# Projections in 64-row halves over two phases, and inverse denominators repeated by DMA: attention and channel mix on one core

**Trace summary.** One profiled execution on the slowest core, in us unless ns is written; L12 is line 12 of the kernel. 1 busy time (PEld: TensorE's weight loads), 2 busy tenths in 40 slices (PEclk: granted clock), 3 DMA queues, 4 the chain that ended last, 5 costly groups with the idle time before them and its releaser, 6 DMA issues. The chain is left out here.

```text
span 1653.6 us, 38154 instructions
## 1 busy us (share of the span) xinstructions
PE 1588.0 (96%) x12672; PEld 1053.3 (64%) x12672; DVE 1422.2 (86%) x5170; ACT 1102.6 (67%) x1480; POOL 1095.9 (66%) x1577
## 2 busy tenths in 40 slices
PE   4899999999999999999999999999999999999985
PEld 4566666666666666666666666666666666666643
DVE  6888888898888898888898888899888889888872
ACT  3466776666777666677676677666677666677643
POOL 6467676667776767767766767666767666777531
PEclk9899999999999999999999999999999999999987
DMA  5323344432344433344442344443334443234411
GB/s 147 81 67 80 96 112 118 117 79 74 92 111 118 118 90 76 79 114 115 118 100 77 80 105 112 118 112 78 79 93 112 118 118 79 77 90 111 105 28 40
DMA packets 92675, 158.53 MB, mean 96 GB/s; under 512 B 30016, under 2 KB 62912, under 8 KB 92480
## 3 DMA queue, kind: packets, MB, share of 16 engines
q1 hardware_dynamic: 92480, 156.10, 38.4%
HBM read 18.61 MB, written 16.78 MB: 21 GB/s over the span
## 5 line engine op out<-in xcount | busy, mean ns | idle before, releaser
L606 DVE CUSTOM_DVE_ANT_0 top<-top,causal 128x512 f32<-128x512 f32 (+3 forms) x2048 | 950.7, 522 | 175.2 <-PE top L688 171.7
L508 ACT ACTIVATE probs<-score 128x1024 f32<-128x1024 f32 x640 | 657.1, 1027 | 223.1 <-PE score L705 199.6
L414 POOL TENSOR_SCALAR_AFFINE_SELECT probs<-probs 128x256 f32<-128x256 f32 (+1 forms) x896 | 453.4, 520 | 493.6 <-ACT probs L508 486.9
L688 PE MATMUL top<-k_stack,q_stack 63*128 63x512 f32 (+3 forms) x2048 | 390.0, 376 | 16.8 <-DVE maxes L606 12.9
L688 PEld LDWEIGHTS top<-k_stack,q_stack 63*128 63x128 f32 x2048 | 203.8, 185 | 239.9 <-issue 116.2
L728 PE MATMUL attn<-probs,v_ones 128*17 128x512 f32 (+3 forms) x4096 | 330.0, 440 | 0.9 <-POOL probs L414 0.9
L705 PE MATMUL score<-q_stack,k_stack 64*128 64x512 f32 (+3 forms) x2048 | 313.7, 323 | 5.4 <-ACT probs L508 5.4
L606 DVE DVE_READ_ACCUMULATOR2_ANT maxes<- 128x1 f32 x2048 | 293.0, 143 | 0.0
L705 PEld LDWEIGHTS score<-q_stack,k_stack 64*128 64x128 f32 x2048 | 203.3, 187 | 14.5 <-ACT probs L508 6.0
L728 PEld LDWEIGHTS attn<-probs,v_ones 128*17 128x17 f32 x4096 | 92.9, 97 | 91.4 <-issue 55.0
L656 PE MATMUL bank<-w_o,mix_k 128*128 128x256 f32 x768 | 109.1, 293 | 16.9 <-DVE mix_k L565 16.9
(11 more groups left out here) (76 smaller groups left out, 1924.4 us busy)
## 6 DMA issues: line engine op xcount, KB each, us to landing
q_stack<-split_a SPq DMA_DIRECT2D x192, 256.0 KB, 4.4
k_stack<-split_b SPq DMA_DIRECT2D x192, 256.0 KB, 4.9
x_in<-x SPq DMA_DIRECT2D x32, 512.0 KB, 3.9
o_c<-o_cols SPq DMA_DIRECT2D x256, 64.0 KB, 2.8
out<-total SPq DMA_DIRECT2D x32, 512.0 KB, 3.0
q_stack<-shifts SPq DMA_DIRECT2D x512, 2.0 KB
dens<-o_cols SPq DMA_DIRECT2D x128, 8.0 KB
o_inv<-dens SPq DMA_DIRECT2D x64, 16.0 KB
```

What stands on the lines that cost most here:

```text
L414: ins = nc.gpsimd.affine_select(out=view, in_=view, compare_op=ALU.is_ge, fill=0.0, base=0, pattern=[[0, view.shape[1]], [1, P]], channel_ ...
L508: nc.scalar.activation(probs[:, (NS * b + j) % NPB, :, :], score[:, :, :], ACT.Exp).then_inc(exp_done, 1)
L606: ins = nc.vector.tensor_tensor_reduce(out=part, in0=part, in1=causal[:, SEQ - keys:SEQ], scale=1.0, scalar=LOWEST, op0=ALU.add, op1=ALU.m ...
L688: ins = nc.tensor.matmul(top[u][:, at:at + keys], qs[rows_of, at_pair, tile * P:(tile + 1) * P], ks[rows_of, at_pair, 0:keys], start=True, ...
```

**Starting point.**

| what | value |
|---|---|
| median of 3 runs | 1658.68 us (1658.15 to 1659.18) |
| profiled execution, its own time | 1655.52 us |
| span of the profile | 1653.6 us |
| mean granted TensorE clock | 0.986 |
| TensorE matmul (PE) busy | 1588.0 us, 96% |
| VectorE (DVE) busy | 1422.2 us, 86% |
| ScalarE (ACT) busy | 1102.6 us, 67% |
| GpSimd (POOL) busy | 1095.9 us, 66% |
| DMA queue, share of 16 engines | 38.4% |

**Reference program.**

```
xn = layernorm(x)
q, k, v = einsum(xn, q_w), einsum(xn, k_w), einsum(xn, v_w)          # 16 heads x 16
attn = softmax(where(causal, q k^T / 4, -inf)) v                      # per head
o    = einsum('hdv,bhsv->bsd', o_w, attn)
prev = xn shifted by one token
xr, xk = mu_r*xn + (1-mu_r)*prev, mu_k*xn + (1-mu_k)*prev
mix  = sigmoid(xr W_r) * (square(relu(xk W_k)) W_v)
out  = x + o + mix
```

**Change tried.** Every projection except the two transposes is cut into a product over input rows 0 to 63 and one over rows 64 to 127 of each chunk. An entry of TensorE's table now names two tiles: the lower half of the first is begun, and the upper half of the second, begun in an earlier entry, is finished; their matmuls alternate in program order. Two entries hold one half alone, so a turn has 15 such entries where it had 14 projections. The work of the other engines is laid into other steps, and the banks are dealt out anew. The transposed input is copied to `x_cols` by one pass, and its rounded part is taken from there by a pass of its own (`hi_x`). The inverse denominators are written to device memory and read back from there, each row 16 times, into all 128 rows of `o_inv`; VectorE's shuffle and the clearing of `o_inv` go.

```diff
     PE_WORK = {
-        0: [("v", 0, 1)],
-        2: [("v", 1, 1)],
-        4: [("kf", 0, 1)],
-        5: [("kf", 1, 1)],
-        7: [("r", 0, 1)],
-        8: [("xT", 0, 2), ("xT", 1, 2)],
-        9: [("r", 1, 1)],
-        10: [("wv", 0, 1)],
-        12: [("wv", 1, 1)],
-        13: [("q", 0, 2)],
-        14: [("q", 1, 2)],
-        15: [("op", 0, -1)],
-        17: [("op", 1, -1)],
-        18: [("k", 0, 2)],
-        19: [("k", 1, 2)],
+        0: [(("v", 0, 1), ("k", 1, 1))],
+        2: [(("v", 1, 1), ("v", 0, 1))],
+        3: [(("kf", 0, 1), ("v", 1, 1))],
+        4: [(("kf", 1, 1), ("kf", 0, 1))],
+        5: [(None, ("kf", 1, 1))],
+        7: [(("r", 0, 1), None)],
+        8: [(("xT", 0, 2), ("xT", 0, 2)), (("xT", 1, 2), ("xT", 1, 2))],
+        9: [(("r", 1, 1), ("r", 0, 1))],
+        10: [(("wv", 0, 1), ("r", 1, 1))],
+        12: [(("wv", 1, 1), ("wv", 0, 1))],
+        13: [(("op", 0, -1), ("wv", 1, 1))],
+        14: [(("op", 1, -1), ("op", 0, -1))],
+        15: [(("q", 0, 2), ("op", 1, -1))],
+        17: [(("q", 1, 2), ("q", 0, 2))],
+        18: [(("k", 0, 2), ("q", 1, 2))],
+        19: [(("k", 1, 2), ("k", 0, 2))],
     }
...
     ACT_WORK = {
...
-        10: [("r", 1, 1), ("xT", 0, 2)],
-        11: [("xT", 1, 2)],
-        12: [("copy", 1, 0)],
-        13: [("hi_o", 0, -1), ("hi_o", 1, -1)],
...
+        9: [("xT", 0, 2), ("xT", 1, 2)],
+        10: [("r", 0, 1)],
+        11: [("r", 1, 1), ("hi_o", 0, -1)],
+        12: [("copy", 1, 0), ("hi_o", 1, -1)],
+        13: [("hi_x", 0, 2), ("hi_x", 1, 2)],
...
     DVE_WORK = {
...
-        6: [("recip", 0, -1)],
-        9: [("turned", 3, 0), ("spread", 0, -1)],
+        5: [("recip", 0, -1)],
+        9: [("turned", 3, 0)],
         10: [("mult", 0, -1)],
...
-            def move_inverses(p):
+            def spread_inverses(p):
                 sp.wait_ge(inv_ready, p + 1)
-                if early(p, 1):
-                    sp.wait_ge(o_inv_cleared, 1)
+                wait(sp, o_inv_in, 32 * p)
+                sp.dma_start(inv_rows[:, :], dens[:, :]).then_inc(inv_rows_in, 16)
+                sp.wait_ge(inv_rows_in, 16 * (p + 1))
                 wait(sp, o_scaled, CH * p)
                 for c in range(CH):
-                    sp.dma_start(o_inv[0::DH, c, :], dens[HALF * c:HALF * (c + 1), :]).then_inc(o_inv_in, 16)
+                    sp.dma_start(o_inv[:, c, :], inv_rows[8 * c:8 * c + 8, :].unsqueeze(1).to_broadcast([8, DH, SEQ])
+                                 ).then_inc(o_inv_in, 16)
...
-                if kind == "spread":
-
-                    dve.wait_ge(o_inv_in, 32 * (p + 1))
-                    nc.vector.stream_shuffle(o_inv[:, :, :].rearrange("p c k -> p (c k)"),
-                                             o_inv[:, :, :].rearrange("p c k -> p (c k)"),
-                                             [0] * DH + [DH] * DH).then_inc(o_inv_spread, 1)
...
+            def half(slot, b, u):
...
+                dst, rows_of = bank[bank_of[kind, m]], slice(HALF * u, HALF * (u + 1))
+                if kind in ("q", "k"):
+                    return columns(dst, m, xs, weight[kind], rows_of)
...
+            def halves(begun, finished, b):
+
+                lower, upper = half(begun, b, 0), half(finished, b, 1)
+
+                if upper:
+                    pe.wait_ge(halved[finished[0], finished[1]], b + finished[2] + 1)
+                for at, u, n in sorted([(n / len(lower), 0, n) for n in range(len(lower))] +
+                                       [(n / len(upper), 1, n) for n in range(len(upper))]):
+                    dst, lhs, rhs = (lower, upper)[u][n]
+                    ins = nc.tensor.matmul(dst, lhs, rhs, start=(u == 0 and n == 0), stop=(u == 1 and n == len(upper) - 1),
+                                           skip_group_check=True)
+                    if u == 0 and n == len(lower) - 1:
+                        ins.then_inc(halved[begun[0], begun[1]], 1)
+                    if u == 1 and n == len(upper) - 1:
+                        ins.then_inc(filled[finished[0], finished[1]], 1)
```

More of the change, by code:

```diff
@@ L101, in attention_and_channel_mix @@
-        12: [("copy", 1, 0)],
-        13: [("hi_o", 0, -1), ("hi_o", 1, -1)],
-        14: [("q", 0, 2)],
-        15: [("q", 1, 2)],
+        0: [("k", 0, 1)],
+        1: [("k", 1, 1)],
+        2: [("copy", 3, -1)],
+        3: [("v", 0, 1)],
+        4: [("v", 1, 1), ("hi_r", 0, 1)],
+        5: [("kf", 0, 1), ("hi_r", 1, 1)],
+        6: [("kf", 1, 1)],
+        7: [("copy", 0, 0), ("square", 0, 1)],
+        8: [("square", 1, 1)],
+        9: [("xT", 0, 2), ("xT", 1, 2)],
+        10: [("r", 0, 1)],
@@ L105, in attention_and_channel_mix @@
+        11: [("r", 1, 1), ("hi_o", 0, -1)],
+        12: [("copy", 1, 0), ("hi_o", 1, -1)],
+        13: [("hi_x", 0, 2), ("hi_x", 1, 2)],
+        16: [("hi_k", 0, 2)],
         17: [("copy", 2, 0)],
-        18: [("hi_k", 0, 2)],
-        19: [("k", 0, 2), ("hi_k", 1, 2)],
+        18: [("q", 0, 2), ("hi_k", 1, 2)],
+        19: [("q", 1, 2)],
     }
     DVE_WORK = {
-        0: [("k", 1, 1), ("mix_r", 0, 1)],
-        1: [("mix_r", 1, 1), ("stats", 0, 2)],
-        2: [("stats", 1, 2), ("stats", 2, 2)],
@@ L113, in attention_and_channel_mix @@
-        3: [("stats", 3, 2), ("moments", 0, 2), ("moments", 1, 2), ("moments", 2, 2), ("moments", 3, 2), ("ln", 0, 2)],
-        4: [("turned", 2, 0)],
-        6: [("recip", 0, -1)],
-        9: [("turned", 3, 0), ("spread", 0, -1)],
-        10: [("mult", 0, -1)],
[L118 to L123, removed]
+        0: [("k", 0, 1), ("stats", 0, 2)],
@@ new lines, in attention_and_channel_mix @@
+        1: [("k", 1, 1), ("stats", 1, 2)],
+        2: [("stats", 2, 2), ("stats", 3, 2), ("moments", 0, 2), ("moments", 1, 2), ("moments", 2, 2), ("moments", 3, 2), ("ln", 0, 2)],
+        3: [("mix_r", 0, 1)],
+        4: [("turned", 2, 0), ("mix_r", 1, 1)],
+        5: [("recip", 0, -1)],
+        9: [("turned", 3, 0)],
+        10: [("mult", 0, -1)],
+        11: [("mult", 1, -1)],
+        12: [("lo_o", 0, -1), ("lo_o", 1, -1)],
+        13: [("wv", 0, 1), ("mix_k", 0, 2)],
+        14: [("turned", 0, 1), ("wv", 1, 1)],
@@ L124, in attention_and_channel_mix @@
+        15: [("op", 0, -1)],
+        16: [("op", 1, -1)],
         17: [("mix_k", 1, 2)],
-        18: [("op", 1, -1)],
-        19: [("turned", 1, 1), ("k", 0, 2)],
+        18: [("q", 0, 2)],
+        19: [("turned", 1, 1), ("q", 1, 2)],
     }
     POOL_WORK = {
[L129 to L133, removed]
+        3: [("rstd", 0, 2)],
@@ L134, in attention_and_channel_mix @@
+        4: [("rows", 0, 2), ("rows", 1, 2)],
+        5: [("lo_r", 0, 1), ("rows", 2, 2)],
+        6: [("lo_r", 1, 1), ("rows", 3, 2)],
+        7: [("square", 0, 1)],
         8: [("square", 1, 1), ("lo_square", 0, 1)],
         9: [("lo_square", 1, 1)],
[L136 to L140, removed]
+        10: [("d", 0, 2)],
+        11: [("d", 1, 2)],
+        13: [("x", 0, 2)],
+        14: [("x", 1, 2)],
@@ L141, in attention_and_channel_mix @@
+        16: [("res", 0, 1), ("res", 1, 1)],
+        17: [("res", 2, 1), ("res", 3, 1)],
         18: [("lo_k", 0, 2)],
-        19: [("res", 2, 1), ("res", 3, 1)],
+        19: [("lo_k", 1, 2)],
     }
     NR = 3
-    SLOTS = [slot for j in range(NS) for slot in PE_WORK.get(j, [])]
+    SLOTS = [begun for j in range(NS) for begun, _ in PE_WORK.get(j, []) if begun]
     bank_of = {
-        ("v", 0): 0, ("v", 1): 2, ("kf", 0): 0, ("kf", 1): 1, ("r", 0): 0, ("xT", 0): 1, ("xT", 1): 2, ("r", 1): 0,
-        ("wv", 0): 0, ("wv", 1): 2, ("q", 0): 0, ("q", 1): 1, ("op", 0): 2, ("op", 1): 1, ("k", 0): 2, ("k", 1): 1,
+        ("v", 0): 1, ("v", 1): 2, ("kf", 0): 0, ("kf", 1): 1, ("r", 0): 0, ("xT", 0): 1, ("xT", 1): 2, ("r", 1): 1, ("wv", 0): 2, ("wv", 1): 0,
+        ("op", 0): 1, ("op", 1): 2, ("q", 0): 0, ("q", 1): 1, ("k", 0): 2, ("k", 1): 0,
@@ L208, in attention_and_channel_mix @@
         dens = sb("dens", [P, HALF], f32)
+        inv_rows = nc.dram_tensor("inv_rows", [HEADS, SEQ], f32, kind="Internal").ap()
         score = ctx.enter_context(nc.psum_tensor("score", [P, 2, SEQ], f32))
@@ L227, in attention_and_channel_mix @@
         drained = {(kind, m): sem(f"drained_{kind}{m}") for kind, m, _ in SLOTS}
-        x_split, apart_ready, mix_summed, mix_hi, mix_split = (
-            sem("x_split"), sem("apart_ready"), sem("mix_summed"), sem("mix_hi"), sem("mix_split"))
+        halved = {(kind, m): sem(f"halved_{kind}{m}") for kind, m, _ in SLOTS if kind != "xT"}
+        x_hi, x_split, apart_ready, mix_summed, mix_hi, mix_split = (
+            sem("x_hi"), sem("x_split"), sem("apart_ready"), sem("mix_summed"), sem("mix_hi"), sem("mix_split"))
         qk_hi, act_hi, squared, act_split = sem("qk_hi"), sem("act_hi"), sem("squared"), sem("act_split")
-        o_inv_cleared, den_in, o_in, o_inv_in, o_inv_spread = (
-            sem("o_inv_cleared"), sem("den_in"), sem("o_in"), sem("o_inv_in"), sem("o_inv_spread"))
```

(84 more changed lines are left out.)

**Outcome.** Change in run time: +22.3%.

The changed kernel takes 2029.43 us (median of 4 runs, 2024.85 to 2030.58) against 1658.41 us before: 1.2231 times as long, 95% interval 1.221 to 1.2252. The profiled execution took 2029.43 us with a span of 2027.7 us; its mean granted TensorE clock is 0.881, where the kernel before had 0.986.

What follows compares the result with a forecast made beforehand. The prediction took TensorE to bound the kernel and summed 1658.7 - 26 (paired halves) - 8 (VectorE relief, earlier inverses) + 6 (longer-held banks) = about 1630 us, range 1588 to 1680.

Steps and rivals of the forecast that it cites:

- TensorE bounds the kernel and its waits for other engines are small: Whole kernel: TensorE busy 1588.0 of 1653.6 us, largest wait 16.9 us; a batch lasts about 48.8 us, nearly all TensorE work.
- Relief of VectorE and earlier inverses: Output projection's wait for VectorE, 16.9 us: dropping the shuffle and having inverses earlier should remove say 8 us.
- A pair of halves takes 1.44 us where a full projection took 1.60: TensorE projections: 15 entries at 1.44 us against 14 at 1.60 save 0.8 us per batch, 26 us in 32 batches.
- VectorE is not the bound, and losing its shuffle is worth little: VectorE's shuffle of 1.36 us per batch, 43 us in all, goes; counted only within the 8 us off TensorE's wait.
- Longer-held banks cost 6 us at the second r tile: Second r tile needs a bank that ScalarE empties in the same step: perhaps 0.2 us per batch, 6 us lost.
- The rival named: Projections: pairs still take 1.60 us, the fifteenth entry adds 51 us, about 1710 us; slower by over 0.2% given 0.23.

**Why the prediction was wrong.**

The main cause of the longer time is one moved call in the DMA queue, which the prediction did not price at all. The second transfer of head outputs out of `o_cols` now stands behind the inverses, whose way through device memory makes the queue wait twice more. ScalarE may not overwrite `o_cols` before that transfer has landed, so its copy waits 304.5 us in the profile (12.4 before). With that call alone put back, the changed kernel took 1693.15 us and not 2029.43: 336 of the 371 us lost. With that call alone moved in the kernel before, it took 1873.43 us against 1656.91. The forecast would have failed without it too: 1693.15 us is above its range (1588 to 1680), and there VectorE, which it held not to be the bound, keeps TensorE waiting (1634.6 us with part of VectorE's work left out).

Point by point:

- *TensorE bounds the kernel and its waits for other engines are small, so the sum goes by its steps.* True of the kernel before, and the step that failed: it took for granted that no other engine would keep TensorE waiting after the change, and put the moved transfer at nothing without a reason. A batch went from 49.2 us (the prediction read 48.8) to about 60.6. The one step with the late copy went from 2.72 us (821.77 to 824.49) to 14.29 us (1057.30 to 1071.59), and TensorE stood idle for 9.19 us of it.
- *Relief of VectorE and earlier inverses remove part of the 16.9 us in which the output projection waits for VectorE, 8 us gained.* Of the 16.9 us, 10.9 are a single wait in the last batch, so 6.0 us lay in all the others; these went, and the last one grew to 14.3. Nor were the inverses early: with the head outputs put back ahead of them, VectorE's multiplication waited 32.7 us for their landing. In the change as it stands the new way of the inverses cost 133 us over the shuffle (1896.48 to 2029.43).
- *A pair of halves takes 1.44 us where a full projection took 1.60.* Right: 1.41 us (512 columns) and 1.46 (256), and 1.46 for a lone half. The neighbours became shorter as well: the pair of 512-column maxima went from 0.34 us to a median of 0.25. The Trainium skill, page "TensorEngine Tiling (Array Packing)", section "Key Properties", says that a change of tiling mode drains the engine; the two shorter groups agree with that, though no run here separated the drain from the rest.
- *VectorE is not the bound, and losing its shuffle is worth little.* Wrong for the changed kernel. With the head outputs put back ahead of the inverses, the old shuffle put back cost 35 us (1693.15 to 1728.15), and taking some 1.9 us of VectorE work out of each batch (two multiplications and two subtractions, 0.69 us each and then 0.22) gained 59 us (1693.15 to 1634.6), against 12 us in the kernel before. What the halves save on TensorE, VectorE mostly takes back in steps 12 to 15 of the 20 of a batch. VectorE's own work was laid into other steps as well, and whether the halves or that new order make it late was not tried.
- *Longer-held banks cost 6 us at the second r tile.* Not seen: with the head outputs put back ahead, the step in which that tile is begun took 1.98 us, against 2.26 before.
- *The rival named, a pair that still takes 1.60 us, with 1710 us.* Not what happened, and too small by far.

Where the time lies that stays with the head outputs put back ahead, the profile of that kernel shows; it is of an execution of 1702.14 us, with a span 46.8 us longer than that of the kernel before. Of these, 14.3 us lie ahead of the fourth batch's transposes, 20.5 us in the 28 batches behind them, and 12.0 us after the last batch's. Which of the new tables' moves makes start and end late was not tried.

Part of the loss is the clock. After 8.82 us of idleness TensorE's granted clock from 1007.0 to 1011.6 us is 0.50, that is 1.2 GHz, and from 1012 to 1016 us it is 1.00, that is 2.4 GHz. The Trainium skill, page "TensorE: Matmul & The Clock Gate", section "What's actually happening", gives these two states, 1.2 GHz for an idle array and 2.4 GHz for a busy one, and the trace agrees. Behind the wait of 9.19 us one batch later, the attention product of 8 matmuls takes 1.83 us and not 0.98, the transposes 1.90 and not 1.02: 1.73 us per batch, some 55 us in 32 batches, an estimate from these four durations.

**What to carry to other kernels.**

A queue that waits in program order is an engine of its own: for each transfer that a diff moves, look up who waits for its landing, and what waits now stand ahead of it. A buffer's release is as much a deadline as a datum's arrival. Where a bound engine is made faster by a tenth in some steps, check step by step whether the next engine has idle time there; a mean of 86% busy hid that VectorE was busy for 9.7 of the 10.4 us of steps 12 to 15 in the kernel before (831.69 to 842.09 us).

**What the runs showed of the hardware that was not expected.**

In the changed kernel, a 32 KB write to device memory took 4.0 us from issue to landing (median of 32); with the head outputs put back ahead of it, the same write took 2.2 us, and why it is shorter there was not tried. In that kernel the two repeated reads of 256 KB, issued behind the write at 795.17 us, released VectorE at 801.88 us, 6.7 us later. A lone 64-row half of 12 x 256 columns takes as long as two interleaved halves of 24 matmuls in all, 1.46 us: in this trace the second half costs nothing.
